# Adding the corner rows on the vector engine in two more tiles of a sampling, attention and expert kernel

## What was changed

The list of tiles in which the vector engine adds the products of the two corner rows gets the tiles 5 and 6. In these tiles TensorE transposes 2 corners of each half and pair of points in place of 4.

```diff
-ROWS_FIRST = (0, 2, 3, 4, 7, 8)
+ROWS_FIRST = (0, 2, 3, 4, 5, 6, 7, 8)
```

## What the kernel has to compute

```python
v00 = gather(y0i, x0i)
v01 = gather(y0i, x0i + 1)
v10 = gather(y0i + 1, x0i)
v11 = gather(y0i + 1, x0i + 1)
out = v00*(1-wx_)*(1-wy_) + v01*wx_*(1-wy_) + v10*(1-wx_)*wy_ + v11*wx_*wy_
...
keys = jnp.einsum('bnpc,dc->bnpd', sampled, W_k)
values = jnp.einsum('bnpc,dc->bnpd', sampled, W_v)
```

## The kernel as it stood

| what | value |
|---|---|
| time, median of 3 runs | 3451.9 us (3451.36 to 3452.03) |
| profiled execution: its own time, its span | 3447.63 us, 3445.8 us |
| TensorE busy | 3102.2 us (90%) |
| vector engine busy | 2793.6 us (81%) |
| ScalarE busy | 2122.0 us (62%) |
| GpSimd busy | 2347.9 us (68%) |
| shares of the chain of waits | TensorE 53%, vector 19%, ScalarE 10%, DMA 5%, sync engine's queue 4% |
| loads of image chunks on the chain, first three chunks left out | 14, of 8.73 to 13.19 us, one in each of the passes 1 to 14 |
| sample transposes (L491) | 3328, 431.0 us |
| additions of corner rows (L1085, wbuf<-wbuf) | 192, 691 ns in the median |

### One profiled run, no edit

One profiled execution on the slowest core, in us unless ns is written; L12 is line 12 of the kernel. 1 busy time (PEld: TensorE's weight loads), 2 busy tenths in 40 slices (PEclk: granted clock), 3 DMA queues, 4 the chain that ended last, 5 costly groups with the idle time before them and its releaser, 6 DMA issues.

```text
span 3445.8 us, 90049 instructions
## 1 busy us (share of the span) xinstructions
PE 3102.2 (90%) x36896; PEld 2675.1 (78%) x36896; DVE 2793.6 (81%) x4768; ACT 2122.0 (62%) x4401; POOL 2347.9 (68%) x2052
## 2 busy tenths in 40 slices
PE   4466999999999999999999999999999999998988
PEld 3355878788787888888888888878788787877776
DVE  1258798888989889898988989898888979889973
ACT  2234766666576666667666666767666666766655
POOL 0377777677676767767676777767677777767700
PEclk9978999999999999999999999999999999999999
DMA  8693947658394765839476584948668494853300
GB/s 248 206 336 105 313 154 247 222 174 273 116 316 143 245 219 182 270 121 316 137 249 217 177 271 127 317 131 257 210 189 259 137 312 129 269 173 96 97 9 8
DMA packets 681990, 686.98 MB, mean 199 GB/s; under 512 B 76156, under 2 KB 599408, under 8 KB 665072
## 3 DMA queue, kind: packets, MB, share of 16 engines
q1 hardware_dynamic: 583280, 412.66, 38.8%
q0 software_dynamic: 98304, 268.57, 24.3%
HBM read 406.34 MB, written 274.73 MB: 198 GB/s over the span
## 4 chain that ended last, share of the span: by engine, by line
PE 53%; DVE 19%; ACT 10%; DMA 5%; SPq 4%; issue 4%; POOL 4%; DVEq 0%; POOLq 0%; ACTq 0%
PE hb L640 10%; PE yb L655 9%; PE sa L491 7%; PE hb L509 5%; ACT hid L956 5%; DMA img<-x_dram 5%; PE sa L425 5%; DVE wbuf L1085 4%; POOL gath L402 4%; DVE kv_sb L1085 3%; PE xt L425 3%; PE sa L449 2%; SPq L354 2%; PE cb L425 2%; PE cb L572 2%
## 5 line engine op out<-in xcount | busy, mean ns | idle before, releaser
L402 POOL DMA_INDIRECT gath<-corner_map,idx x2048 | 2347.7, 1146 | 929.0 <-issue 618.9
L1085 DVE TENSOR_TENSOR wbuf<-gath,w 128x1024 f32<-128x1024 f32 x512 | 615.4, 1222 | 156.9 <-PE sa L491 90.8
L956 ACT ACTIVATE hid<-hb 128x1024 f32<-128x1024 f32 x496 | 508.5, 1025 | 213.2 <-PE hb L640 209.7
L655 PE MATMUL yb<-hid,w 128*64 128x128 f32 x7936 | 550.4, 280 | 64.1 <-ACT hid L956 43.5
L640 PE MATMUL hb<-xgT,w 64*128 64x128 f32 x7936 | 569.9, 283 | 15.6 <-ACT kv_sb L752 14.4
L640 PEld LDWEIGHTS hb<-xgT,w 64*128 64x128 f32 x7936 | 489.6, 187 | 108.1 <-issue 104.8
L655 PEld LDWEIGHTS yb<-hid,w 128*64 128x64 f32 x7936 | 430.7, 137 | 145.7 <-ACT hid L956 96.6
L491 PE MATMUL sa<-id_sb,wbuf 128*128 128x128 f32 x3328 | 431.0, 281 | 22.7 <-DVE wbuf L1085 22.5
L425 PE MATMUL sa<-id_sb,img 128*128 128x128 f32 x2048 | 347.7, 296 | 92.8 <-DMA img<-x_dram 63.3
L491 PEld LDWEIGHTS sa<-id_sb,wbuf 128*128 128x128 f32 x3328 | 368.8, 143 | 52.0 <-issue 26.8
L752 ACT ACTIVATE rows<-sa 128x512 f32<-128x512 f32 x512 | 306.7, 599 | 162.1 <-PE sa L425 161.1
(11 more groups left out here) (197 smaller groups left out, 4163.8 us busy)
## 6 DMA issues: line engine op xcount, KB each, us to landing
corner_map<-rows SPq DMA_DIRECT2D x224, 1024.0 KB
img<-x_dram SPq DMA_DIRECT2D x128, 1024.0 KB
gath<-corner_map,idx POOLq DMA_INDIRECT x2048
corner_map<-rows SPq DMA_DIRECT2D x32, 960.0 KB
out_dram<-outb SPq DMA_DIRECT2D x32, 256.0 KB, 3.0
interp_sb<-interp_dram SPq DMA_DIRECT2D x1, 1024.0 KB, 9.1
w<-w_dram SPq DMA_DIRECT2D x1, 512.0 KB
w<-w_dram SPq DMA_DIRECT2D x2, 252.0 KB
```

The costliest lines, as they stand in the source:

```text
L402: pool.indirect_dma_start(gath[s][:, p, :], None, corner_maps[par].rearrange("y x c -> (y x) c"), bass.IndirectOffsetOnAxis(idx[par][:, g, ...
L655: last = mm(yb[a * C:(a + 1) * C, 0:128], w2[:, e * C:(e + 1) * C], (hid if sampled or h == 0 else hid_end)[:, a, n, :], start=(h == 0 and ...
L956: nc.scalar.activation(to.rearrange("p a n f -> p (a n f)"), bank[:, :], ACT.Relu).then_inc(h_relu, 1)
L1085: return V.tensor_tensor(out_, a, b, op)
```

## Forecast, written ahead of the run

At the change the load of image chunk 6, not TensorE, was taken as the limit: nearly all of about 31 us saved would become idle time, with 1 or 2 us from two other pairs, giving 3450 us (3438 to 3457).

## Measured

Change in run time: +1.8%.

The changed kernel takes 3511.92 us (median of 3 runs, 3511.2 to 3515.11) against 3451.9 us: 1.0176 times the time of before, 95% interval 1.0149 to 1.0202, so 60 us slower. The profiled execution took 3511.92 us, with a span of 3510.1 us. The mean granted clock of TensorE over the span fell from 0.98 to 0.957.

What follows compares the result with a forecast made beforehand.

Steps and rivals of the forecast that it cites:

- What limits the tiles 5 and 6.: Around tiles 5 and 6: the load of image chunk 6, 9.78 us long, ends TensorE's 2.19 us wait.
- What the change removes and adds.: Tiles 5 and 6: eight transposes fewer each, about 1.0 us; two vector engine additions of 0.69 us a tile, 2.8 a pair.
- Where the saving goes.: TensorE ahead of chunk 6: it comes to the wait 2 us sooner and idles about 4 us there.
- "So nearly all 31 us vanish.": Whole span: sixteen pairs would save about 31 us, but fourteen have such a load on the chain, so nearly all is lost.
- That the additions fall into idle time.: Vector engine, tiles 5 and 6: 2.8 us of additions a pair fit into its 2.60 us wait for logits.
- a gain of a microsecond or two: The two of sixteen pairs without such a load on the chain: 1 or 2 us expected from them.
- The small gain left open,: Chunk 5 ends about 1 us sooner, so its store and chunk 7's load start sooner, helping pairs that wait for it.
- The way to slower that was named,: Earlier store or moved gathers take bandwidth; chunk 6 lands 1 us later in fourteen pairs: 3466 us; slower by over 0.2%: 0.09.

## Review

### Why the prediction was wrong

The prediction was 3450 us (3438 to 3457), no change, with 9% for slower; the kernel took 3511.92 us. The main cause: TensorE's saved time became idle time ahead of a load, and behind that idle time its granted clock fell from 1.00 to 0.50 (from 2.4 to 1.2 GHz), in each of fourteen passes. The halves of those passes with the wait, tiles 3 to 10, took 54.2 us more, of 64.3 us in the spans.

- *What limits the tiles 5 and 6.* The prediction said that the load of chunk 6 ends the wait there, not TensorE. Right: the chain after is the same, with a load of 9.90 us against 9.78.
- *What the change removes and adds.* Eight transposes fewer a tile, about 1 us, and two additions of 0.69 us. Right: 16 took 1.97 us and 8 take 1.09, and an addition still takes 692 ns in the mean.
- *Where the saving goes.* TensorE would idle about 4 us ahead of chunk 6 in place of 2.19. Right: 3.73 us in the pass beside it, 2.07 to 3.89 over the fourteen, and 44.2 us in sum against 21.9, so that some 22 of about 25 us saved there became idle time.
- *"So nearly all 31 us vanish."* This step failed. It took idle time of TensorE as free, and priced the work behind the wait at the full clock. In the pass looked at, the clock fell to 0.50 during the wait and was back 8.9 us behind it; TensorE was busy all that time, and half of it, 4.5 us, was lost. Over the fourteen passes it was busy for 130 us at half rate, so about 65 us were lost, in stretches that took 54.2 us more in all. Four image transposes went from 0.66 to 1.12 us, 16 expert matmuls from 1.16 to 2.08.
- That this is the cause, and not the additions, two runs show, beside 3454.14 us for the kernel before. With eight transposes a tile put back that nothing reads, and the additions kept, the kernel took 3445.09 us, and the clock halved behind one of the fourteen waits. With the transposes halved and the additions left out, so that two corners are missing in these tiles, it took 3503.77 us, and the clock halved behind all fourteen.
- *That the additions fall into idle time.* Right for passes 1 to 14: the vector engine's wait for the logits even grew, from 33.0 to 80.3 us, and with the additions kept and TensorE's work put back the halves with the wait took 1445.3 us in sum, against 1449.3 before. Wrong for pass 15, which has no image chunks: for the two passes without such a load the prediction hoped for a gain of a microsecond or two, but the tiles 3 to 10 of pass 15 took 4.5 us longer (93.3 against 88.8). That is the additions': with TensorE's work put back these tiles still took 92.1 us, and with the additions left out 88.2.
- *The small gain left open,* that chunk 7 comes sooner: before, four passes waited 0.34 to 0.98 us for it, 2.7 us in sum, and after none did. A TensorE slowed behind the wait for chunk 6 would have hidden these waits too, so this can't be told apart.
- *The way to slower that was named,* a load of chunk 6 that lands later through contention, was not it. From chunk 4's last copy to the landing it took 17.3 us after (1624.60 to 1641.90) and 17.5 before (1601.03 to 1618.56), and to TensorE's start on the chunk 16.8 and 17.0 us in the median of the fourteen passes.

The Trainium skill, in "TensorE: Matmul & The Clock Gate", section "HAM oscillation — how this bites in real kernels", describes the like in a matmul kernel: TensorE waits for a DMA in every tile, its clock is cut, and each next tile starts slow. The trace agrees, here with one such wait in a pass: 0.50 behind the wait of 3.73 us. By that rule the forecast of about 4 us of idle time in each of fourteen passes was itself a warning.

What stays open is where the boundary lies. With chunk 6 loaded sooner the changed kernel had waits of 0.98 to 2.25 us, and the clock fell behind half of them, once behind 1.90 us; the kernel before kept it behind 2.19 us. What TensorE did ahead of the wait differs as well, by 16 transposes, and it seems to count: of the waits of 1.4 to 2.3 us, the clock halved behind 8 of 14 in the changed kernel with and without the move of the load, and behind 1 of 17 in the kernel before and the one with the transposes put back. An experiment on that alone was not run, so it stays open how much of the loss is due to the longer wait and how much to the thinner work ahead of it.

### What to carry to other kernels

Before work is taken off TensorE, look for the wait that its saved time will run into, and ask what the clock does behind it: where a saving only lengthens an idle time, the row to read is the granted clock of the stretch behind the wait. Two savings need not add up: shortening the wait alone, by a later store of output, took 34 us off (3420.52 us), cutting TensorE's work ahead of the wait added 60, and both together gave 3452.7 us, the time of before. Busy time that rises while the instruction count falls is a sign to look for on the page.

### What the hardware showed that was not expected

Where the idle time was longer by 1.5 us (3.73 against 2.19), with 16 transposes fewer ahead of it, the work behind it lost about 4.5 us, three times as much. Transposes that nothing reads, 1 us in each of two tiles, made the changed kernel faster by 67 us (3445.09 against 3511.92). And a load issued some 4.5 us sooner (in the median 3.5 us behind chunk 4's last copy, not 8.0) let TensorE start on the chunk only 1.4 us sooner (15.4 us behind that copy, not 16.8): it met more other traffic, or so it seems, and took 10.75 to 12.80 us where the changed kernel's took 8.09 to 10.00 in thirteen of fourteen passes. That the other traffic is the reason was not tested.
